# Graph-network stack on eight cores: degrees of two groups by a product of their own, summed exps in the last softmax, new orders

### What does this kernel compute?

```python
def hypergraph_conv(x, adj, W, b):            # layer 0, twice, with relu and a layer norm between
    H = (adj != 0); w = adj[:, 0, :]
    Dn = einsum('nce,ne->nc', H, w); Dn = where(Dn > 0, 1 / Dn, 0)
    Be = 1 / H.sum(axis=1)
    m = Be * einsum('nce,nch->neh', H, x @ W.T)
    return Dn * einsum('nce,neh->nch', H, m) + b
def gat(x, adj, W, a):                        # layer 1
    e = leaky_relu(Wh @ a1 + (Wh @ a2).T, 0.2); att = softmax(where(adj > 0.5, e, -9e15), axis=1)
    return elu(att @ Wh)
def gcn(x, adj, W, b):                        # layer 2
    A = max(adj != 0, eye); dinv = rsqrt(A.sum(-1))
    return tanh(dinv * A * dinv.T @ (x @ W) + b)
def attention(X, adj, mask, Wqk, Wv):         # layer 3
    q, k = split(X @ Wqk); agg = adj @ (k * mask)
    w = mask * sum(q * agg, -1) / 16
    return softmax(w, axis=1)[:, :, None] * (X @ Wv)
for layer in (L0, L1, L2, L3): x = layernorm(x + layer(x, adj))
```

### What was edited?

- For groups 0 and 1 (EARLY), the weighted degree and the degree come from a small product of their own (D_cols: HT times the columns w and 1), which waits for HT only; VectorE reads them from PSUM (D_early). S_product then has 128 columns for these groups.
- HTB of these groups is computed on VectorE (HTB_early) and not on GpSimd.
- Groups 2 and 3 share one Dinv, as before; S_product stays as it was for them.
- In the last softmax, the sums come from a second exp over the row of scores in PSUM with an accumulated output (e_row on ScalarE), for all four groups; no p_sum is left in the order.
- All four orders are new.

```diff
 PE_ORDER = """
     warm:0 warm:1 warm:2 warm:3 warm:4 warm:5 warm:6 warm:7 warm:8 warm:9 warm:10 warm:11 warm:12 warm:13 warm:14
-    warm:15 warm:16 S_product:0 warm:17 S_product:1 warm:18 warm:19 warm:20 warm:21 D_rows:0 warm:22 warm:23 warm:24
-    warm:25 warm:26 warm:27 D_rows:1 px:0 warm:28 px:1 h:0 W2_mean h:1 S_product:2 S_product:3 y:0 D_rows:2 ss:0
-    W2_beta px:2 qk_product D_rows:3 h:2 py:0 px:3 wa_product y:1 ss:1 h:3 py:1 y:2 ss:2 x1T:0 y:3 x1T:1 py:2 wh:0
-    ss:3 wh1_rows:0 wh:1 py:3 wh1_rows:1 x1T:2 hp:0 wh:2 x1T:3 wh1_rows:2 hp:1 wh:3 nx:0 hp:2 wh1_rows:3 agg:0 nx:1
-    hp:3 agg:1 nx:2 z:0 x3T:0 agg:2 nx:3 u:0 agg:3 x3T:1 wrows:0 z:1 v:0 u:1 x3T:2 z:2 p_sum:0 wrows:1 v:1 x3T:3
-    p_sum:1 u:2 z:3 u:3 wrows:2 v:2 p_sum:2 wrows:3 v:3 p_sum:3
+    warm:15 warm:16 warm:17 warm:18 warm:19 warm:20 D_cols:0 warm:21 warm:22 warm:23 D_cols:1 D_rows:0 S_product:0
+    warm:24 warm:25 S_product:1 warm:26 D_rows:1 warm:27 px:0 warm:28 px:1 h:0 W2_mean h:1 S_product:2 W2_beta
+    S_product:3 y:0 ss:0 D_rows:2 qk_product D_rows:3 px:2 py:0 px:3 h:2 ss:1 wa_product y:1 h:3 ss:2 y:2 py:1 x1T:0
+    y:3 py:2 x1T:1 wh:0 ss:3 wh1_rows:0 wh:1 py:3 x1T:2 wh1_rows:1 hp:0 wh:2 x1T:3 wh1_rows:2 hp:1 wh:3 nx:0 hp:2
+    wh1_rows:3 agg:0 nx:1 hp:3 agg:1 nx:2 x3T:0 z:0 agg:2 nx:3 u:0 agg:3 wrows:0 x3T:1 z:1 v:0 u:1 x3T:2 z:2 wrows:1
+    x3T:3 u:2 v:1 wrows:2 z:3 u:3 v:2 wrows:3 v:3
 """
 DVE_ORDER = """
-    const HT_of:0 B_inv:0 HT_of:1 B_inv:1 D_inv:0 D_inv:1 PT_of:0 PT_of:1 W1_low px_low:1 gamma_sums HT_of:2 HT_of:3
-    B_inv:2 B_inv:3 W2_center beta_sums loops b2_halved degrees D_inv:2 PT_of:2 r_high_b:1 r_high_a:1 h_var:0
-    mask_of:0 px_low:2 r_low_a:1 PT_of:3 y_of:0 r_high_b:2 px_low:3 v0:0 wa_cols h_var:1 r_high_a:2 y_of:1 r_low_a:2
-    v0:1 r_high_a:3 mask_of:1 norm0:0 r_high_b:3 r_low_a:3 h_var:2 norm0:1 y_of:2 v0:2 h_var:3 norm0:2 e_mask:0 y_of:3
-    e_rec:0 v0:3 e_mask:1 v1_pos:0 norm0:3 e_rec:1 v1:0 e_mask:2 norm1:0 v1_pos:1 e_rec:2 v1:1 v1_pos:2 e_mask:3
-    norm1:1 agg_b:0 e_rec:3 v1:2 v2:0 v2_stat:0 norm1:2 v1_pos:3 norm2:0 v1:3 smask_cols agg_b:1 norm1:3 x3_low:0 v2:1
-    v2_stat:1 agg_b:2 uz:0 norm2:1 v2:2 v2_stat:2 agg_b:3 x3_low:1 w_max:0 v2:3 norm2:2 v2_stat:3 uz:1 x3_low:2
-    w_max:1 p_of:0 norm2:3 v3:0 p_of:1 x3_low:3 uz:2 v3:1 norm3:0 w_max:2 uz:3 norm3:1 p_of:2 w_max:3 v3:2 p_of:3 v3:3
-    norm3:2 norm3:3
+    const w_cols HT_of:0 B_inv:0 HT_of:1 HTB_early:0 B_inv:1 D_early:0 HTB_early:1 D_early:1 PT_of:0 PT_of:1 W1_low
+    gamma_sums px_low:1 HT_of:2 HT_of:3 beta_sums B_inv:2 B_inv:3 W2_center r_high_a:1 D_inv loops r_high_b:1
+    b2_halved degrees h_var:0 PT_of:2 r_low_a:1 y_of:0 PT_of:3 px_low:2 v0:0 mask_of:0 px_low:3 wa_cols r_high_a:2
+    r_high_b:2 norm0:0 mask_of:1 r_low_a:2 h_var:1 y_of:1 r_high_a:3 r_low_a:3 smask_cols h_var:2 r_high_b:3 v0:1
+    y_of:2 norm0:1 v0:2 norm0:2 h_var:3 e_mask:0 y_of:3 e_rec:0 v0:3 e_mask:1 v1_pos:0 norm0:3 e_rec:1 v1:0 e_mask:2
+    v1_pos:1 norm1:0 e_rec:2 v1:1 v1_pos:2 norm1:1 e_mask:3 agg_b:0 e_rec:3 v1:2 v2:0 v2_stat:0 v1_pos:3 norm1:2
+    norm2:0 v1:3 agg_b:1 x3_low:0 norm1:3 agg_b:2 v2:1 v2_stat:1 v2:2 uz:0 norm2:1 agg_b:3 v2_stat:2 w_max:0 x3_low:1
+    v2:3 v2_stat:3 norm2:2 p_of:0 uz:1 norm2:3 x3_low:2 w_max:1 v3:0 uz:2 p_of:1 x3_low:3 v3:1 norm3:0 w_max:2 uz:3
+    norm3:1 p_of:2 w_max:3 v3:2 p_of:3 v3:3 norm3:2 norm3:3
 """
 ACT_ORDER = """
-    small_loads S_of:0 S_of:1 W1_high px_high:0 px_high:1 r_b:0 r_a:0 W2_high r_sq:0 r_b:1 S_of:2 S_of:3 h_mean2:0
-    r_a:1 adjTm_of:0 beta_row px_high:2 uv_raw r_sq:1 ATd_of:0 r_b:2 px_high:3 ATd_of:1 h_mean2:1 r_a:2 r_sq:2
-    adjTm_of:1 r_b:3 r_a:3 UV_high norm0:0 x1_copy:0 h_mean2:2 norm0:1 r_sq:3 x1_copy:1 wh_cols:0 h_mean2:3 score_of:0
-    e_exp:0 norm0:2 wh_cols:1 wh_scaled:0 score_of:1 x1_copy:2 h_exp:0 e_exp:1 norm0:3 wh_cols:2 wh_scaled:1 x1_copy:3
-    score_of:2 h_exp:1 e_exp:2 norm1:0 wh_scaled:2 wh_cols:3 nx_copy:0 h_exp:2 score_of:3 ATd_of:2 e_exp:3 norm1:1
-    tanh:0 wh_scaled:3 nx_copy:1 ATd_of:3 h_exp:3 adjTm_of:2 norm1:2 norm2:0 nx_copy:2 z_of:0 x3_high:0 tanh:1 norm1:3
-    adjTm_of:3 nx_copy:3 tanh:2 norm2:1 x3_high:1 tanh:3 e_col:0 norm2:2 z_of:1 x3_high:2 norm2:3 e_col:1 z_of:2
-    x3_high:3 norm3:0 z_of:3 e_col:2 norm3:1 e_col:3 norm3:2 norm3:3
+    small_loads S_of:0 S_of:1 W1_high px_high:0 px_high:1 r_a:0 r_b:0 adjTm_of:0 r_sq:0 r_a:1 adjTm_of:1 beta_row
+    S_of:2 S_of:3 r_b:1 h_mean2:0 W2_high r_sq:1 uv_raw px_high:2 px_high:3 r_a:2 r_b:2 r_sq:2 h_mean2:1 r_a:3 r_b:3
+    ATd_of:0 norm0:0 h_mean2:2 x1_copy:0 r_sq:3 norm0:1 adjTm_of:2 ATd_of:1 x1_copy:1 UV_high wh_cols:0 h_mean2:3
+    score_of:0 e_exp:0 wh_cols:1 norm0:2 wh_scaled:0 x1_copy:2 score_of:1 h_exp:0 e_exp:1 norm0:3 wh_cols:2
+    wh_scaled:1 x1_copy:3 score_of:2 h_exp:1 e_exp:2 norm1:0 wh_cols:3 wh_scaled:2 nx_copy:0 h_exp:2 score_of:3
+    e_exp:3 norm1:1 tanh:0 wh_scaled:3 nx_copy:1 h_exp:3 ATd_of:2 norm1:2 ATd_of:3 norm2:0 nx_copy:2 x3_high:0 tanh:1
+    norm1:3 adjTm_of:3 tanh:2 nx_copy:3 z_of:0 norm2:1 x3_high:1 tanh:3 z_of:1 e_row:0 e_col:0 norm2:2 x3_high:2
+    norm2:3 e_col:1 z_of:2 e_row:1 x3_high:3 norm3:0 z_of:3 e_row:2 e_col:2 norm3:1 e_row:3 e_col:3 norm3:2 norm3:3
 """
 POOL_ORDER = """
-    identity HTB_of:0 AT_of:0 HTB_of:1 HTB_of:2 HTB_of:3 sq_sum:0 W2_low deg_rsqrt h_rstd:0 r_low_b:1 AT_of:1 xb_of:0
-    xb_of:1 sq_sum:1 r_low_b:2 scale0:0 h_rstd:1 xb_of:2 sq_sum:2 scale0:1 r_low_b:3 h_rstd:2 sq_sum:3 xb_of:3
-    scale0:2 h_rstd:3 UV_low scale0:3 scale1:0 scale1:1 scale1:2 scale2:0 scale1:3 scale2:1 scale2:2 scale2:3 scale3:0
-    scale3:1 scale3:2 scale3:3
+    identity HTB_of:2 HTB_of:3 sq_sum:0 r_low_b:1 xb_of:0 h_rstd:0 xb_of:1 xb_of:2 sq_sum:1 W2_low scale0:0 AT_of:0
+    sq_sum:2 r_low_b:2 h_rstd:1 deg_rsqrt xb_of:3 r_low_b:3 h_rstd:2 scale0:1 sq_sum:3 scale0:2 h_rstd:3 AT_of:1
+    UV_low scale0:3 scale1:0 scale1:1 scale1:2 scale2:0 scale1:3 scale2:1 scale2:2 scale2:3 scale3:0 scale3:1 scale3:2
+    scale3:3
 """
 
 
...
-    BATCHES = ((0, 1), (1, 2), (2, NG))
+    EARLY = (0, 1)
+
+    LATE = len(EARLY)
+
+    ROW_SUMS = (0, 1, 2, 3)
 
     ON_DVE = (((0,),) * 4,) * 4
 
@@ -84,9 +88,6 @@
 
     def nth(groups, g):
         return groups.index(g) + 1
-
-    def batch_of(g):
-        return [n for n, (first, end) in enumerate(BATCHES) if first <= g < end][0]
 
...
+        def degrees_of(g):
+            return ps[:, 2 * g + 1, G * N:G * N + 2 * G].rearrange("p (q c) -> p q c", q=G)
...
+            def D_cols(g):
+
+                pe.wait_ge(s_wone, 1)
+                pe.wait_ge(s_HT, done(g, G))
+                for q in range(G):
+                    last = mm(degrees_of(g)[:, q, :], HT[:, g, q, :], w_one[:, g, q, :], start=True, stop=True)
+                last.then_inc(s_Dps, 1)
+
             def S_product(g):
-                pe.wait_ge(s_HTB, done(g))
-                pe.wait_ge(s_wBe, done(g))
-                if g == NG - 1:
-
-                    pe.wait_ge(s_w2, 1)
-                for q in range(G):
-                    last = mm(incidence_of(g)[:, q, :], HTB[:, g, q, :], HTx[:, g, q, :], start=True, stop=True)
-                last.then_inc(s_Sps, 1)
+                if g in EARLY:
+                    pe.wait_ge(s_HTBe, done(g, G))
+                    for q in range(G):
+                        last = mm(incidence_of(g)[:, q, 0:N], HTB[:, g, q, :], HT[:, g, q, :], start=True, stop=True)
+                    last.then_inc(s_Sps, 1)
+                else:
+                    pe.wait_ge(s_HTB, done(g - LATE))
+                    pe.wait_ge(s_wBe, done(g - LATE))
+                    if g == NG - 1:
+
+                        pe.wait_ge(s_w2, 1)
+                    for q in range(G):
+                        last = mm(incidence_of(g)[:, q, :], HTB[:, g, q, :], HTx[:, g, q, :], start=True, stop=True)
+                    last.then_inc(s_Sps, 1)
 
             def D_rows(g):
                 pe.wait_ge(s_ident, 1)
-                pe.wait_ge(s_Dinv, batch_of(g) + 1)
+                if g in EARLY:
+                    pe.wait_ge(s_Dinv, done(g))
+
+                    pe.wait_ge(s_dege, done(g))
+                else:
+                    pe.wait_ge(s_Dinv, LATE + 1)
...
+            def w_cols():
+
+                dve.wait_ge(adj_of(0), 16)
+                dve.wait_ge(s_const, 1)
+                T.tensor_copy(w_one[:, 0:LATE, :, 0], adjT[:, 0:LATE, :, 0]).then_inc(s_wone, 1)
+
             def B_inv(g):
                 dve.wait_ge(s_HT, done(g, G))
                 T.reciprocal(Binv[:, g, :], Be[:, g, :]).then_inc(s_Binv, 1)
-                T.tensor_tensor(wBe[:, g, :], Be[:, g, :], adjT[:, g, :, 0], ALU.mult).then_inc(s_wBe, 1)
-
-            def D_inv(b):
-                first, end = BATCHES[b]
-                dve.wait_ge(s_S, end)
-                Dn = S[:, first:end, :, N]
-                T.tensor_scalar(Dsafe[:, first:end, :], Dn, TINY, None, ALU.max).then_inc(s_Dsafe, 1)
-                dve.wait_ge(s_Dsafe, b + 1)
```

(74 more changed lines are left out.)

### Where does the old version spend its time?

The page is one execution under the profiler, slowest core; times in us unless marked ns, Lnnn a source line. Parts: engine busy times, 40 slices in busy tenths (PEclk is TensorE's granted clock), DMA queues, the critical chain, the costliest instruction groups (busy, mean ns, idle before and its releaser), DMA issues.

```text
span 103.2 us, 1950 instructions; the slowest of 8 cores (100.3 to 103.2 us)
## 1 busy us (share of the span) xinstructions
PE 92.3 (89%) x622; PEld 85.3 (83%) x622; DVE 72.8 (71%) x273; ACT 57.0 (55%) x142; POOL 51.7 (50%) x98
## 2 busy tenths in 40 slices
PE   5993999999999999999999999979999999999200
PEld 5982998898989999999987879858898999999100
DVE  1005566994485383893557979899989999999950
ACT  1301342576367526787339999999785377246040
POOL 2006000217999998998889621409324404413440
PEclk9999999999999999999999999999999999999955
DMA  0889999571000000000000000000000000002223
GB/s 14 109 86 236 383 314 182 136 226 59 0 0 0 6 0 0 3 0 0 6 3 0 0 0 0 0 3 0 6 0 0 0 0 0 6 0 102 102 102 102
DMA packets 5017, 5.64 MB, mean 55 GB/s; under 512 B 1168, under 2 KB 3728, under 8 KB 5008
## 3 DMA queue, kind: packets, MB, share of 16 engines
q1 hardware_dynamic: 4576, 5.52, 20.3%
q10 hardware_dynamic: 432, 0.01, 0.2%
HBM read 4.47 MB, written 1.05 MB: 54 GB/s over the span
## 4 chain that ended last, share of the span: by engine, by line
PE 44%; DVE 30%; POOL 7%; DMA 7%; ACT 6%; issue 3%; POOLq 0%; DVEq 0%; ACTq 0%
PE ps L449 8%; PE ps L331 8%; PE ps L337 7%; DMA adjT<-in_adj_t 7%; DVE bn L679 6%; PE ps L404 3%; PE ps L446 3%; DVE VY L793 3%; POOL rstd L1017 3%; PE ps L463 3%; DVE VY L775 3%; DVE X L687 3%; PE ps L342 2%; DVE VY L756 2%; DVE FT_lo L653 2%
## 5 line engine op out<-in xcount | busy, mean ns | idle before, releaser
L1013 POOL TENSOR_TENSOR vare<-mv,eps 128x2 f32<-128x2 f32 x16 | 3.5, 222 | 25.9 <-DVE mv L682 25.8
L935 ACT ACTIVATE X<-VY,nmr,rstd 128x256 f32<-128x256 f32 x16 | 9.6, 601 | 7.2 <-POOL nmr L1020 7.1
L679 DVE BATCH_NORM_STATS2 bn<-VY 128x6 f32<-128x256 f32 x32 | 11.9, 415 | 0.0
L1017 POOL TENSOR_TENSOR rstd<-vare,neg_half 128x2 f32<-128x2 f32 x16 | 11.1, 697 | 0.0
L980 POOL TENSOR_TENSOR HTB<-HTx,Binv 128x256 f32<-128x256 f32 x4 | 2.4, 614 | 16.6 <-DVE Binv L621 16.6
L342 PE MATMUL ps<-ones 128*128 128x128 f32 x58 | 9.8, 334 | 1.1 <-DVE ones L556 1.1
L342 PEld LDWEIGHTS ps<-ones 128*128 128x128 f32 x58 | 9.2, 248 | 1.1 <-DVE ones L556 1.1
L331 PE MATMUL ps<-wuv_hi,FT_hi 128*128 128x256 f32 x32 | 9.8, 307 | 0.0
L870 ACT ACTIVATE r<-ps,b_sb 128x256 f32<-128x256 f32 x16 | 6.5, 473 | 4.6 <-PE ps L337 2.9
L331 PE MATMUL ps<-wuv_hi,FT_lo 128*128 128x256 f32 x32 | 9.0, 282 | 0.0
L331 PE MATMUL ps<-wuv_lo,FT_hi 128*128 128x256 f32 x32 | 9.0, 281 | 0.0
(11 more groups left out here) (139 smaller groups left out, 281.9 us busy)
## 6 DMA issues: line engine op xcount, KB each, us to landing
raw_w<-in_w_t SPq DMA_DIRECT2D x2, 512.0 KB, 11.3
out_x<-X SPq DMA_DIRECT2D x3, 256.0 KB, 2.4
adjT<-in_adj_t SPq DMA_DIRECT2D x2, 256.0 KB, 7.9
X<-in_x SPq DMA_DIRECT2D x2, 256.0 KB, 10.1
X<-in_x SPq DMA_DIRECT2D x1, 512.0 KB, 8.9
raw_qk_t<-in_wqk_t SPq DMA_DIRECT2D x1, 512.0 KB, 11.8
raw_gat_t<-in_gat_w_t SPq DMA_DIRECT2D x1, 256.0 KB, 10.7
raw_gat<-in_gat_w SPq DMA_DIRECT2D x1, 256.0 KB, 10.9
```

Of the source, the lines that this page charges most:

```text
L679: T.bn_stats(bn6[:, layer, g, q, :], V[:, g, q, :]).then_inc(s_bn[layer], 1)
L935: A(X[:, g, q, :], V[:, g, q, :], ACT.Identity, scale=rstd[:, layer, g, q:q + 1], bias=nmr[:, layer, g, q:q + 1]).then_inc(s_xna[layer], 1)
L1013: P.tensor_tensor(vare[:, layer, g, :], mv[:, layer, g, :, 1], eps[:], ALU.add).then_inc(s_vare[layer], 1)
L1017: P.tensor_tensor(rstd[:, layer, g, :], vare[:, layer, g, :], neg_half[:, 0:G], ALU.pow).then_inc(s_rstd[layer], 1)
```

### How fast was the old version?

| | us |
|---|---|
| median time, 2 runs | 104.69 (104.23 to 105.15) |
| the profiled execution | 105.41 |
| its span, slowest core (core 1) | 103.2 |
| spans of the other cores | 100.3 to 101.3 |
| TensorE, VectorE, ScalarE, GpSimd busy on core 1 | 92.3, 72.8, 57.0, 51.7 |

### What was expected?

TensorE was taken to bound nearly the whole kernel, with VectorE as full in the last third. From 104.7 us, 1.1 for the start and 0.5 for the end were taken off: 103.1 us, range 101.9 to 104.6.

### Faster or slower?

Run time went down by 0.84%.

| | kernel before | changed kernel |
|---|---|---|
| median time, us | 105.05 (31 runs) | 103.95 (32 runs) |
| ratio of the two | | 0.9916, 95% interval 0.9895 to 0.9938 |
| profiled execution, us | 105.41 | 104.07 |
| its slowest core, us | 103.2 (core 1) | 102.2 (core 2) |
| its other cores, us | 100.3 to 101.3 | 100.9 to 101.6 |

The change makes the kernel faster by 0.9%, about 1 us; 1.6 us had been forecast. Already the spans say something odd: the slowest core is 1.0 us shorter, but the other cores are no shorter than before, the median core even longer (100.8 before, 101.2 after).

The account below looks back on a forecast made before the run.

Parts of the forecast that it names:

- the start: From adj to h:0: a shorter chain starts h:0 near 14.2 instead of 15.50 us; 1.1 of the 1.3 us kept.
- the end: Last softmax: four p_sum products, about 1.1 us of TensorE, go; counted as 0.5 us since VectorE carries most of the chain.
- VectorE's own work ahead of it: Before px:0: about 3.7 us of VectorE work from 7.69 us, so PT:0 ends near 11.8 and px:0 starts near 12.1.
- The feared way out: Behind the start: gamma_sums waits for W2, h:1 starts late, row exps delay x3_high and norm3; gains lost, 105.3 us.

### Why was the prediction right in its direction and wrong in its size?

**The outcome.** The kernel became 1.1 us faster by the medians (105.05 to 103.95 us, ratio 0.9916) where 1.6 were forecast, 1.1 from the start and 0.5 from the end. The measured gain has two parts. With the start of before put back and all else changed the kernel took 104.40 us over 22 runs, against 105.14 over 49 runs of the kernel before: 0.7 us come from the orders and sums behind h:1 (the product with W1 for the second group). The new start brings the remaining 0.45 us, by making the slowest core less slow and not by making the cores faster.

**The start: the step that failed.** The forecast took the first products from the slowest core of the profile, where they waited for a chain from adj, and let every core gain 1.1 us. On that core adj had come at 7.69 us. For such a core the forecast was good: it had 1.3 us for h:0, and the way from adj to h:0 measured 7.92 us with the old start and 6.54 with the new, 1.4 less. But on the seven other cores adj came between 3.64 and 4.40, and h:0 started at 12.68 to 13.46 us, ahead of the 14.2 forecast for the changed kernel. With the change it starts at 13.00 to 14.23 on all eight. What gets better is the late core: h:0 at 15.61 with adj at 7.69 before, 13.98 with adj at 6.57 after.

**What starts px:0 (the first product with X) on the other cores.** The forecast made VectorE's own work ahead of it the bound, 3.7 us from adj, and said that two or three warm-ups would stand where there were many. (The twelve that it saw there are the records of six products.) But both orders have 28 warm-ups ahead of px:0. On the seven cores with an early adj before, and on all eight after, TensorE works through them from 1.06 us on without a wait, so its own queue is the bound there and no shorter chain could help. On core 2 after the change VectorE had the H of both groups by 5.1 us and stood idle from 5.6 until D_cols:0 had run at 8.49, behind 21 of the warm-ups. The change adds two D_cols to this queue, 0.37 us each, which is most of the 0.9 us by which h:0 starts later in the two profiled executions (medians 12.9 and 13.8). The pace of the warm-ups adds to it: the same 42 records of 21 products took 6.4 us on core 6 and 7.6 us on core 2 after the change, and why is open.

**The 0.9 us are more than the usual price.** In the profiled execution of the kernel before no core waited for X. In the traces of four executions with the old start (the kernel before, two with the changed rest, one with the row exps alone) 12 of 32 cores waited 0.2 to 1.7 us for X; in four with the new start 3 of 32. With adj before 5 us, h:0 started at 13.3 us in the median with the old start and at 13.7 with the new. Over many executions the median core is 0.5 us later with the new start than with the old one in front of the same rest (101.5 against 101.0 us), and just as the kernel before (101.55).

**Why it still gains.** The time is that of the slowest core of eight. Slowest less median core was 1.30 us over 49 executions of the kernel before, 1.05 with the old start and the changed rest, 0.52 with the whole change. In the traces the latest h:0 of the eight cores came at 15.61, 14.69, 13.73 and 15.28 us with the old start, and at 14.23, 14.02, 14.40 and 14.32 with the new. What is left at the slowest core is 0.3 us (102.4 to 102.1), and 0.45 in the time, not 1.1.

**What was shown by moving the load.** With the first adj load issued behind the first X load, so that adj came at 6.7 to 10.5 us in the traces, the kernel before took 109.83 us and the changed one 107.87, medians of four runs each. At the same arrival, near 9.0 us, h:0 started at 18.19 and at 15.52. So the new start bears a late adj better. That a late adj is what makes the slowest core slow in every ordinary execution isn't shown: a core with adj after 6.5 us is in two of the four traces with the old start, and in a third the slowest core had waited 1.68 us for X, against which the new start does nothing that these runs show. With four warm-ups taken from the changed kernel the median core came 0.5 us earlier, the slowest stayed at 102.1 us and the time at 103.89 (three runs), as it would if only the slowest core counts.

**The end: a term that the runs do not show.** The forecast counted 0.5 us for the four p_sum products, 1.1 us of TensorE's work, though it said itself that VectorE carries the chain there. From the first v3 to the last it takes 9.5 us where it took 9.6. With the row exps alone, in the orders of before, the ratio was 0.9967 (0.9925 to 1.0009), which holds 0 as well as 0.5 us, and in the trace a core took 85.3 us from h:0 to its last compute instruction, 0.2 more than before. In the changed orders the product doesn't fit as it was placed: put back, with its first one behind z:2, it made the kernel 109.62 us long, because p_of:0 stands ahead of uz:1 on VectorE and waited for it, and the granted clock of TensorE was 0.56 to 0.59 for 4 us behind the waits that followed.

**The orders: the term that was left out.** The forecast gave the new orders nothing. From h:0 to the last compute instruction a core took 85.1 us before and 84.6 to 84.7 after, on all eight cores of each execution, so the orders and the sums together save 0.45 us: 0.35 ahead of the first v3 and 0.1 from there on. As the exchange of the sums alone saved nothing there, this gain comes from the orders, alone or together with the sums. Which of the moves does it isn't shown, nor is the difference to the 0.7 us of the timings. One thing that the new orders do is plain, though. With the new start in front of the old orders the kernel took 106.40 us, 1.1% more than before, as Dinv on VectorE took 2.06 us for 128 x 4 elements, held until GpSimd's 2.36 us W2_low ended. With Dinv moved ahead, b2_halved was held for 2.46 us instead, and the ratio was 1.0079. In the changed orders W2_low runs at 31.9 us, away from that chain. The new start does not work with the old orders.

**The feared way out** didn't come: gamma_sums ahead of px_low:1 waited for W2 0.3 us at most on two cores, and TensorE didn't wait for it.

The holding of Dinv and b2_halved by GpSimd in the two runs with the new start and the old orders fits what the Trainium skill, "SBUF — State Buffer", section "Who interferes with whom", states: an instruction of VectorE with two SBUF inputs contends with one of GpSimd that reads SBUF. A `tensor_scalar` can as well, in a mode that uses both ports, and there, says the Trainium skill, "Whoever issues first gets the shared pair for the whole instruction". The trace agrees: Dinv, with two SBUF inputs, started 0.32 us behind GpSimd's W2_low, took 2.06 us instead of 0.36 and ended 0.02 us after it; b2_halved, a `tensor_scalar`, started 0.06 us behind it and took 2.46 instead of 0.29.

### What carries over to other kernels?

On eight cores, read the stage in question on every core before pricing a change to it: the slowest core of one profile may be slow for a reason, such as a load at 7.69 us instead of 4, that the other seven don't have. Count what stands ahead of a product in its engine's own queue, too: a shorter chain of inputs gives nothing while 28 warm-ups have still to run. A start made tolerant of a late load pays through the slowest core, and may cost the median one; look at both numbers, over many executions. And before a small instruction is added to VectorE's order, look at what GpSimd starts within the next tenth of a microsecond: a shift of 0.07 us here ended in an instruction 1.7 us longer.

### What did the runs show of the hardware?

- The same load lands at very different times on the cores of one execution: the first adj load between 3.64 and 7.69 us in one, between 6.7 and 10.5 us when issued second.
- An idle stretch of TensorE can cost twice. After 4.04 us without work, at the start, the eight warm-up records took 1.80 instead of 1.05 us at a granted clock of 0.50, the lower level of 1.2 GHz. After 2.74 us on a core of the changed kernel, with adj at 10.48, the granted clock was 0.77 from 12 to 14 us and 0.50 from 14 to 16. At the end, after waits of 1.34 and 0.79 us, it was 0.59 and 0.56 over the next 4 us, so mostly at that level, and a product took 0.41 us instead of 0.28. After idling 0.75, 1.54 and 1.72 us at the start no such thing was seen: the granted clock stayed at 1.00. The Trainium skill, "TensorE: Matmul & The Clock Gate", section "What's actually happening", says that "the default state is throttled, and activity releases the throttle". The trace agrees: the clock fell behind idling, and was back at 0.92 in the two microseconds after those at 0.50. The warm-ups that seemed to be in the way shorten the idling when adj is late, as with adj near 9 us, where TensorE idled 0.75 us with 21 of them ahead and a shorter chain, and 4.04 with 17 and the longer one.
